# A reordered opening, and two biases as products of a row of ones

## The chip, the cores and the metric

One core of a Trainium2 chip runs the whole program. Its engines work side by side, each through its own list of instructions, and wait for each other on semaphores: TensorE (PE in the profile, with PEld for its weight loads), VectorE (DVE), ScalarE (ACT), GpSimd (POOL), and SyncE (SP), which here issues every DMA. The metric is the device time of one launch in microseconds (us), as the median of several runs.

## The reference

The input x has 4 sequences of 256 rows of 512 numbers (1024 rows in all); a context has 4 times 64 rows. Four blocks follow one another, each added to x and each behind a layer norm:

```
x = x + xattn0(layernorm(x), ctx)   # 32 query heads of 128, 4 key/value heads; keys: x rows and context rows
x = x + ffn0(layernorm(x))          # x @ W_base.T + b_base + routed low-rank experts (top 2 of 8)
x = x + xattn1(layernorm(x), ctx)   # 32 heads, 8 key/value heads; keys: context rows; biases bq, bkv, bo
x = x + ffn1(layernorm(x))          # gate/up/down with 1792 columns
```

Only the first block reads keys and values from x; both attentions read keys and values from the context. All arithmetic is float32.

## The kernel before

Every float32 operand of a matmul is split into two parts, hi (a rounded copy) and lo (the rest), and a product is three matmuls: hi x hi, lo x hi, hi x lo, which stand on lines 1383 to 1385 for nearly all of the kernel. ScalarE writes hi, and VectorE (for some weights GpSimd) subtracts it to get lo.

*The opening (keys and values).* The key and value weights of both attentions come in 12 chunks of 512 KB (`chunks`), into three raw buffers (`kvw_raw`, which lie where the attention's `prob` will be) and, split, into three more (`kvw`, where its `PT` will be). Each chunk gives blocks of products (`kv_blocks`, 48 in all): `kc` and `vT`/`vc` blocks multiply by the context, `kx` and `vx` blocks by the layer-normed x. A block with 256 columns ("narrow") is 12 matmuls of 256 columns; a `kx` block ("wide") is 12 of 512. TensorE's `kv_block(n)` goes through them in order into four banks; ScalarE's `block_out(n)` empties a bank into one of two `kv_val` buffers and writes its hi part into one of four slots of `stage`; VectorE writes the lo part; SP stores the slot into scratch tensors in HBM, with one DMA per part (two for a block, four for `vc`, lines 407 to 425). ScalarE may write a slot again only when the store of the block four before has landed (line 775), and TensorE may use a bank again only when ScalarE has emptied it (line 1397). The layer norm of x is mixed into the first blocks: `ln_stats` and `ln_apply` on VectorE, `ln_std` and `ln_hi` on ScalarE, `ln_T` (transposes) on TensorE, `ln_lo` on VectorE.

*The first attention* goes over 64 steps, one for a pair of heads and a sequence. In step t TensorE makes a piece of Q (from the step's weights `wq`, split by GpSimd from `wq_raw`), the scores of step t-2, the transposes of step t-3, the products with V of step t-4 and with the output weights of step t-6. `stage` lies where Q will be, so ScalarE writes the first Q only when all stores of the opening have landed (lines 829 to 832). The loads of the first K and V are issued by SP between the last stores (`first_loads`, line 476). GpSimd normalises the probabilities (lines 664 and 668); in its program the split of the next `wq` stands ahead of the normalisations of a step.

*The biases.* `b_base` is broadcast to all partitions by a DMA, and GpSimd adds it to x in eight additions (line 685) after the layer norm has read x. `bo` is handled in the same way, with eight additions on VectorE in the steps 3 and 4 of the second ("folded") attention (line 1307), where its pipeline of 32 steps is being filled.

The order of all this is written out by hand; each engine does its own list in order, and SP too, so a DMA behind a waiting DMA waits with it.

## Time and profile before

| | us |
|---|---|
| median of 3 runs | 1417.84 (1417.35 to 1418.2) |
| the profiled execution | 1415.03 |
| its span (first to last instruction) | 1413.2 |
| TensorE busy | 1349.9 (96%) |
| VectorE busy | 872.0 (62%) |
| ScalarE busy | 707.7 (50%) |
| GpSimd busy | 512.1 (36%) |

TensorE is the engine that is nearly always busy. Its granted clock over the span is 0.984 of full speed. Up to 116 us the span holds the opening, to some 792 the first attention, to some 853 the first feed-forward block, to some 1160 the folded attention, and then the second feed-forward block. In the rows below a line of a timeline gives start, duration, engine, line, operation and what it writes and reads; brackets give the idle time of the engine before it and what ended it. "x8" stands for eight in a row that are merged.

### The profile page before, as it was taken

How to read it: one execution, taken by the hardware profiler on the slowest of the kernel's cores; microseconds unless marked ns; L12 is line 12 of the kernel's file. 1: busy time of each engine (PE TensorE's matmuls, PEld its weight loads, DVE VectorE, ACT ScalarE, POOL GpSimd, SP SyncE). 2: the span in 40 equal slices, each digit the busy share in tenths (PEclk: the TensorE clock that was granted, in tenths of full speed). 3: DMA queues.
4: the chain of work that ended last, by engine and by line, in shares of the span. 5: the costliest groups of instructions: out<-in, count | busy, mean ns of one | idle time of the engine just before them, and what ended most of it. 6: DMA issues, size and time to landing. Idle time of an engine off the chain costs nothing.

```text
span 1413.2 us, 25272 instructions
## 1 busy us (share of the span) xinstructions
PE 1349.9 (96%) x7464; PEld 1176.5 (83%) x7464; DVE 872.0 (62%) x1834; ACT 707.7 (50%) x1926; POOL 512.1 (36%) x801
## 2 busy tenths in 40 slices
PE   5997999999999999999999897999999988999998
PEld 4896888888888888888888686899999976888886
DVE  6443666666666666666666768777777786334333
ACT  4544554554545445445445324777667664333332
POOL 0012644455445455454444305555555410001001
PEclk8999999999999999999999999999999999999999
DMA  5686100220002200021000103222223012232331
GB/s 178 210 241 202 38 23 16 67 67 26 26 22 56 62 30 30 32 82 35 15 15 1 60 16 99 80 68 75 73 78 108 19 45 83 96 105 90 96 105 67
DMA packets 82405, 100.21 MB, mean 71 GB/s; under 512 B 15857, under 2 KB 50737, under 8 KB 82225
## 3 DMA queue, kind: packets, MB, share of 16 engines
q1 hardware_dynamic: 82352, 99.57, 22.8%
q8 instruction: 26, 0.43, 0.1%
q14 instruction: 27, 0.21, 0.0%
HBM read 82.70 MB, written 16.84 MB: 70 GB/s over the span
## 4 chain that ended last, share of the span: by engine, by line
PE 88%; DVE 4%; SPq 2%; DMA 2%; ACT 2%; issue 1%; POOL 0%; POOLq 0%; ACTq 0%; DVEq 0%
PE bank L1383 26%; PE bank L1385 26%; PE bank L1384 26%; PE bank L1486 6%; DMA vscr<-arena 2%; PE bank L1516 1%; PE bank L1517 1%; PE bank L1633 1%; DVE xnT_lo L1058 1%; DVE xn L1051 1%; PE bank L1420 1%; SPq L423 1%; DVE xres L1307 1%; PE bank L1626 0%; DVE bn L1037 0%
## 5 line engine op out<-in xcount | busy, mean ns | idle before, releaser
L1383 PE MATMUL bank<-arena 128*128 128x320 f32 (+2 forms) x952 | 344.9, 362 | 12.9 <-DVE arena L1124 6.3
L1385 PE MATMUL bank<-arena 128*128 128x320 f32 (+2 forms) x952 | 339.2, 356 | 0.0
L1384 PE MATMUL bank<-arena 128*128 128x320 f32 (+2 forms) x952 | 338.3, 355 | 0.0
L1117 DVE TENSOR_REDUCE negmax<-bank 128x1 f32<-128x320 f32 x256 | 125.8, 491 | 218.3 <-PE bank L1385 218.2
L843 ACT ACTIVATE arena<-bank 128x384 fp32r<-128x384 f32 x256 | 126.1, 493 | 240.6 <-PE bank L1486 240.3
L1383 PEld LDWEIGHTS bank<-arena 128*128 128x128 f32 x952 | 180.5, 190 | 47.8 <-issue 14.3
L1383 PE MATMUL bank<-xnT_hi,arena 128*128 128x512 f32 x512 | 212.1, 414 | 7.6 <-DVE xnT_lo L1058 6.1
L1384 PEld LDWEIGHTS bank<-arena 128*128 128x128 f32 x952 | 180.8, 190 | 32.2
L1385 PE MATMUL bank<-xnT_lo,arena 128*128 128x512 f32 x512 | 202.1, 395 | 0.0
L1384 PE MATMUL bank<-xnT_hi,arena 128*128 128x512 f32 x512 | 201.9, 394 | 0.0
L1385 PEld LDWEIGHTS bank<-arena 128*128 128x128 f32 x952 | 180.5, 190 | 23.5
L664 POOL TENSOR_SCALAR prob<-prob,rinv 128x64 f32<-128x64 f32 x256 | 81.9, 320 | 286.7 <-DVE rinv L1144 286.7
L1136 DVE TENSOR_TENSOR arena<-bank,arena 128x384 fp32r<-128x384 f32 x256 | 140.9, 551 | 24.3 <-ACT arena L843 24.3
L668 POOL TENSOR_SCALAR prob<-prob,rinv 128x320 f32<-128x320 f32 x256 | 137.5, 537 | 42.5 <-POOL prob L664 42.5
L849 ACT ACTIVATE prob<-bank,negmax 128x320 f32<-128x320 f32 x256 | 134.0, 524 | 5.8 <-DVE negmax L1117 5.8
L1486 PE MATMUL bank<-ident,prob 128*128 128x128 f32 x768 | 125.0, 271 | 0.0
L1383 PE MATMUL bank<-arena,xnT_hi 128*128 128x256 f32 (+1 forms) x384 | 114.5, 298 | 8.8 <-ACT prob L914 5.1
L1383 PEld LDWEIGHTS bank<-xnT_hi,arena 128*128 128x128 f32 x512 | 97.1, 190 | 24.2 <-issue 3.9
L1385 PEld LDWEIGHTS bank<-xnT_lo,arena 128*128 128x128 f32 x512 | 97.0, 189 | 21.1
L1385 PE MATMUL bank<-arena,xnT_hi 128*128 128x256 f32 (+1 forms) x384 | 113.7, 296 | 0.0
L1384 PE MATMUL bank<-arena,xnT_lo 128*128 128x256 f32 (+1 forms) x384 | 113.7, 296 | 0.0
L1384 PEld LDWEIGHTS bank<-xnT_hi,arena 128*128 128x128 f32 x512 | 97.5, 190 | 15.9
(142 smaller groups left out, 2441.0 us busy)
## 6 DMA issues: line engine op xcount, KB each, us to landing
wo_raw<-wo SPq DMA_DIRECT2D x24, 512.0 KB, 3.5
wq_raw<-wq SPq DMA_DIRECT2D x32, 256.0 KB, 2.6
wq_raw<-wq1T SPq DMA_DIRECT2D x32, 256.0 KB, 2.7
prob<-gateT SPq DMA_DIRECT2D x28, 256.0 KB, 3.0
prob<-upT SPq DMA_DIRECT2D x28, 256.0 KB, 3.5
wo_raw<-downT SPq DMA_DIRECT2D x28, 256.0 KB, 2.6
vscr<-arena SPq DMA_DIRECT2D x48, 128.0 KB, 2.1
arena<-kscr SPq DMA_DIRECT2D x16, 320.0 KB, 3.6
```

What stands on the lines that cost most here:

```text
L423: sp.dma_start(vscr0[h:h + 2, 0:S2, z, 2 * part + half, KT - 1, :].rearrange("h p d -> p h d"), st[S2 * half:S2 * half + S2, z].rearrange( ...
L664: pool.tensor_scalar(prob[:, r, keys:keys + S2], prob[:, r, keys - S2:keys], rinv[:, r, 0:1], 1.0, ALU.mult, ALU.mult).then_inc(a.norm, 1)
L668: pool.tensor_scalar(prob[:, r, 0:keys], prob[:, r, 0:keys], rinv[:, r, 0:1], 1.0, ALU.mult, ALU.mult).then_inc(a.norm, 1)
L843: act.activation(PT[:, 0, (k - 3) % 2, 0:nkt, u * P:(u + 1) * P], psT[u % 2][:, 0:nkt * P].rearrange("p (t q) -> p t q", t=nkt), ACT.Copy) ...
L849: act.activation(prob[:, r, 0:keys], psS[u % 2][:, 0:keys], ACT.Exp, bias=negmax[:, r, 0:1], accum_out=rowsum[:, r, 0:1]).then_inc(a.exp, 1)
L1051: dve.tensor_scalar(xn[:, tt % 4, :], xres[:, tt, :], mv[:, tt, 0:1], rstd[:, tt:tt + 1], ALU.subtract, ALU.mult).then_inc(ln_xn, 1)
L1117: dve.tensor_reduce(negmax[:, r, 0:1], psS[u % 2][:, 0:keys], AX, ALU.max, negate=True).then_inc(a.negmax, 1)
L1136: dve.tensor_tensor(PT[:, 1, (k - 3) % 2, 0:nkt, cols], psT[u % 2][:, 0:nkt * P].rearrange("p (t q) -> p t q", t=nkt), PT[:, 0, (k - 3) % ...
L1383: pe.matmul(dst, wT[0], mv_[0], start=first, stop=False)
L1384: pe.matmul(dst, wT[1], mv_[0], start=False, stop=False)
L1385: return pe.matmul(dst, wT[0], mv_[1], start=False, stop=last)
L1486: last = pe.transpose(psT[u % 2][:, kt * P:(kt + 1) * P], prob[:, r, kt * P:(kt + 1) * P], ident[:])
```

## The change

Several edits in one kernel:

- *Head.* The context and the first weight chunk come in halves (context half, weight half, context half, weight half), each split as soon as it is there; the first block starts on the first two. x follows later in SP's list than the head, and the other chunks after and between the pieces of x.
- *Order of the blocks.* A key chunk gives its context blocks first, and the context blocks of the first four chunks are put ahead of and between the x blocks, so that eight context blocks and four x blocks are the first twelve. The layer norm's parts move: its first part stands ahead of the first block's subtraction on VectorE.
- *GpSimd* makes the lo parts of chunks 1 to 3 (VectorE did).
- *One DMA per store* (two for `vc`). For that the scratch tensors and the tile of V have a new layout: K is loaded with two DMAs (x part, context part) and V with three.
- *Early K and V.* All 20 loads of the first group stand behind the store of block 30 (the first of chunk 7). The blocks of chunk 8 and on use staging slots of their own (`stage1`), so that the first Q waits for the stores of blocks 0 to 39 only.
- *Late blocks.* The last four blocks (44 to 47) are made inside the steps 0 to 3 of the attention. The loads of the next Q and output weights still follow behind the last store in SP's list.
- *Biases.* Each bias row is split into hi and lo on two partitions, in the attention, and moved by four DMAs of one row into a tile `brow` that is zero in its other partitions. In the first feed-forward block a matmul of `ones_r` (ones in two rows) by that tile starts each of the eight sums; in the folded attention it starts each of the last eight output sums. The eight additions on GpSimd and the eight on VectorE are gone.

The core of the diff:

```
-        V = carve(2, B, KT, HD)
+        V = carve(B, KT, 2, HD)
...
-                parts = [("kx", 0, 512), ("kc", 0, B * S2), ("kx", 1, 512)] if y == 0 else [("kc", 0, B * S2)]
-                return [(k, h + j, n, w) for j in range(2) for k, n, w in parts]
+                parts = [("kc", 0, B * S2), ("kx", 0, 512), ("kx", 1, 512)] if y == 0 else [("kc", 0, B * S2)]
+                return [(k, h + j, n, w) for k, n, w in parts for j in range(2)]
...
+        kv_blocks = (kv_blocks[0:4] + kv_blocks[8:10] + kv_blocks[4:6] + kv_blocks[10:12] + kv_blocks[6:8]
+                     + kv_blocks[12:])
...
-        kv_stores = [4 if kind == "vc" else 2 for _, kind, _, _, _ in kv_blocks]
+        kv_stores = [2 if kind == "vc" else 1 for _, kind, _, _, _ in kv_blocks]
...
+        split_after = {4: 12, 5: 13, 6: 16, 7: 18, 8: 28, 9: 30, 10: 40, 11: 42}
+        LATE = NB - 4
+
+        def kv_bank(n):
+
+            return psKV[2 + n % 2] if n >= LATE else psKV[n % 4]
+
+        def staged(n, w):
+
+            return stage1[:, :, n % 4, 0:w] if n >= N0 else stage[:, :, n % 4, 0:w]
...
-            sp.dma_start(cT[:], ctxT).then_inc(ctx_in, 16)
-            chunk_in(0)
+            for n in range(4):
+                sp.dma_start(head(n)[1], head(n)[2]).then_inc(head_in[n], 16)
             sp.dma_start(bkv_sb[:], bkv).then_inc(b1_in, 16)
+            x_load(0)
             sp.dma_start(bq_sb[:], bq).then_inc(b1_in, 16)
-            x_load(0)
+            chunk_in(1)
             x_load(1)
-            chunk_in(1)
+            chunk_in(2)
             x_load(2)
             x_load(3)
-            chunk_in(2)
             chunk_in(3)
...
-                    for z in range(2):
-                        sp.dma_start(kscr0[h, :, z, 2 * part:2 * part + 2, 0:L],
-                                     st[:, z].rearrange("p (b k) -> p b k", b=2)).then_inc(done, 16)
+                    sp.dma_start(kscr0[h, :, :, 2 * part:2 * part + 2, :].rearrange("p z b k -> p z (b k)"),
+                                 st).then_inc(done, 16)
...
-                sp.dma_start(K[:, :, b, :].bitcast(F32), kscr0[g, :, :, b, :]).then_inc(a.k_in[b], 16)
-
-            def load_v(g, b):
+                sp.dma_start(K[:, :, b, 0:L].bitcast(F32), kscr0[g, :, :, b, :]).then_inc(a.k_in[b], 16)
+                sp.dma_start(K[:, :, b, L:KEYS].bitcast(F32), kcscr0[g, :, :, b, :]).then_inc(a.k_in[b], 16)
+
+            def load_v(hp, hh, b):
+
+                g = 2 * hp + hh
                 wait(sp, a.pv, B * (PPG * g - 1) + b + 1 if not isinstance(g, int) or g else 0)
-                sp.dma_start(V[:, :, b, 0:KT - 1, :].bitcast(F32), vscr0[g, :, :, b, 0:KT - 1, :]).then_inc(a.v_in[b], 16)
+                sp.dma_start(V[:, b, 0:KT - 1].rearrange("p t z d -> p (t z) d").bitcast(F32),
+                             vscr0[hp, :, b, :, :, hh, :].rearrange("p t z d -> p (t z) d")).then_inc(a.v_in[b], 16)
...
+            for n in range(NB):
                 c = starts(n)
-                if c == 1:
-                    chunk_in(4)
-                if c is not None and 1 <= c < len(chunks) - 4:
-                    chunk_in(c + 4)
+                if c is not None and 1 <= c < len(chunks) - 3:
+                    chunk_in(c + 3)
                 if c == 4:
                     const_loads()
+                    load_wo(0)
                 store(n)
-                if n >= N0 + 2 and n % 2:
-                    first_loads((n - N0 - 2) // 2)
+                if c == 7:
+                    for r in range(4):
+                        sp.wait_ge(kv_stored[r], stored(blocks_through(5), r))
+                    for b in range(B):
+                        load_k(0, b)
+                        load_v(0, 0, b)
...
+            for r in range(4):
+                sp.wait_ge(kv_stored[r], stored(N0, r))
             for dp in range(PPG):
                 load_wq(dp + 1, 0)
                 load_wq(dp + 1, 1)
                 load_wo(dp + 1)
...
+            for c in range(1, 4):
+                pool.wait_ge(kvw_hi, c)
+                pool.tensor_tensor(kvw[:, 1, c % 3, :], kvw_raw[:, c % 3, :], kvw[:, 0, c % 3, :],
+                                   ALU.subtract).then_inc(kvw_split, 1)
...
-            pool.wait_ge(const_in, 16 * 5)
-            for tt in range(NT):
-                pool.wait_ge(ln_xn, NT + tt + 1)
-                pool.tensor_tensor(xres[:, tt, :], xres[:, tt, :], bb_bc[:], ALU.add).then_inc(f0_bias, 1)
...
                             if known and t < 4:
                                 for n in range(4):
-                                    act.wait_ge(kv_stored[n], stored(len(kv_blocks), n))
+                                    act.wait_ge(kv_stored[n], stored(N0, n))
                             act.activation(dst, psQ[kq % 2][:], ACT.Copy).then_inc(a.q_hi, 1)
+                            if known and t < 2:
+                                block_out(LATE + t)
...
+            ln_stats(0, 0)
+            ln_apply(0, 0)
+            for n in range(LATE):
...
-                    if t in (3, 4):
-
-                        if t == 3:
-                            dve.wait_ge(const_in, 16 * 5)
-                            dve.wait_ge(ln_xn, 3 * NT)
-                        for tt in range(4 * t - 12, 4 * t - 8):
-                            dve.tensor_tensor(xres[:, tt, :], xres[:, tt, :], bo_bc[:], ALU.add).then_inc(bo_added, 1)
...
+            def late_block(n):
+
+                if n % 2 == 0:
+                    pe.wait_ge(kvw_split, kv_blocks[n][0])
+                kv_block(n)
...
+                        if known and (t < 2 and u == 3 or t in (2, 3) and u == 1):
+                            late_block(LATE + t)
...
+                pe.matmul(psKV[tt % 4][:], ones_r[:], brow[:, 0, :], start=True, stop=False)
...
+                        biased = known and v >= STEPS1 - B
+                        if biased:
+                            pe.matmul(bank_[:], ones_r[:], brow[:, 1, :], start=True, stop=False)
```

## Rows read from the trace of the kernel before

**Rows 1.** The page, part 1: busy us, share of the span, instructions.

```profile
PE 1349.9 (96%) x7464; PEld 1176.5 (83%) x7464; DVE 872.0 (62%) x1834; ACT 707.7 (50%) x1926; POOL 512.1 (36%) x801
```

**Rows 2.** Windows: stretch, length, busy us by engine, granted clock, DMA share, GB/s.

```profile
0.00:40.00 40.00, 21.91 (x98) 18.41 (x99) 23.89 (x49) 16.86 (x30) 1.36 (x17) 0.83 0.51 178
20.00:30.00 10.00, 6.62 (x19) 5.31 (x20) 8.87 (x20) 3.70 (x8) 0.00 (x0) 0.50 0.15 52
90.00:130.00 40.00, 30.60 (x218) 28.21 (x217) 13.93 (x28) 18.08 (x41) 3.46 (x2) 0.96 0.76 225
128.00:132.00 4.00, 3.19 (x9) 2.75 (x10) 1.75 (x3) 2.32 (x4) 0.00 (x0) 0.50 0.83 254
132.00:136.00 4.00, 4.00 (x20) 3.66 (x19) 1.45 (x5) 1.71 (x5) 1.58 (x4) 0.81 0.89 294
```

**Rows 3.** TensorE's timeline: first products of a narrow, a wide, a narrow block.

```profile
60.22 0.28 PE L1383 MATMUL bank<-cT_hi,arena 128*128 128x256 f32 x1
...
61.66 0.40 PE L1383 MATMUL bank<-xnT_hi,arena 128*128 128x512 f32 x1
...
64.40 0.28 PE L1383 MATMUL bank<-cT_hi,arena 128*128 128x256 f32 x1
```

**Rows 4.** Timeline, opening: context copy, last subtraction, first and 24th product.

```profile
4.43 1.06 ACT L744 ACTIVATE cT_hi<-xn 128x1024 fp32r<-128x1024 f32 x1 [2.40 <-DMA xn<-ctxT]
...
7.61 1.23 DVE L1012 TENSOR_TENSOR arena<-prob,arena 128x1024 fp32r<-128x1024 f32 x1 [0.69 <-ACT arena L754]
...
8.98 0.55 PE L1383 MATMUL bank<-cT_hi,arena 128*128 128x256 f32 x1 [8.98 <-DVE arena L1012]
...
14.03 0.32 PE L1385 MATMUL bank<-cT_lo,arena 128*128 128x256 f32 x1
```

**Rows 5.** GpSimd's 1024-wide subtraction; DVE's additions, next maximum; a wait of TensorE.

```profile
L723 POOL TENSOR_TENSOR arena<-wo_raw,arena x8: 2388/2396/2880, 866.3 to 1116.6; 128x1024 fp32r<-128x1024 f32 x8
...
866.26 6.21 DVE L1307 TENSOR_TENSOR xres<-xres,bo_bc 128x512 f32<-128x512 f32 x4
...
879.92 2.50 DVE L1307 TENSOR_TENSOR xres<-xres,bo_bc 128x512 f32<-128x512 f32 x4
882.45 0.76 DVE L1264 TENSOR_REDUCE negmax<-bank 128x4 f32<-128x256 f32 x2
...
PE bank L1383 <- ACT prob L914: 5.1, 2, 3.4
```

**Rows 6.** Timeline, hand-over: first Q copies, first scores, scores of step 4.

```profile
127.34 1.08 ACT L832 ACTIVATE arena<-bank 128x512 fp32r<-128x512 f32 x2 [9.22 <-DMA vscr<-arena]
...
128.81 0.61 PE L1383 MATMUL bank<-arena 128*128 128x320 f32 x1 [5.49 <-DVE arena L1124]
...
142.37 0.39 PE L1383 MATMUL bank<-arena 128*128 128x320 f32 x1 [0.81 <-DVE arena L1124]
```

**Rows 7.** SP's queue: a store of two DMAs, and loads of V.

```profile
63.39 1.11 SPq L412 DMA_DIRECT2D kscr<-arena  x2
...
119.75 0.60 SPq L446 DMA_DIRECT2D arena<-vscr  x1
120.39 1.26 SPq L448 DMA_DIRECT2D arena<-vscr  x2
```

**Rows 8.** The page, part 6: KB of each DMA, us from issue to landing.

```profile
wq_raw<-wq SPq DMA_DIRECT2D x32, 256.0 KB, 2.6
...
vscr<-arena SPq DMA_DIRECT2D x48, 128.0 KB, 2.1
```

**Rows 9.** GpSimd by line: subtraction for Wq, and the normalisation's two instructions.

```profile
L638 POOL TENSOR_TENSOR arena<-wq_raw,arena x32: 1281/1285/1305, 76.9 to 725.6; 128x512 fp32r<-128x512 f32 x32
...
L664 POOL TENSOR_SCALAR prob<-prob,rinv 128x64 f32<-128x64 f32 x256 | 81.9, 320 | 286.7 <-DVE rinv L1144 286.7
...
L668 POOL TENSOR_SCALAR prob<-prob,rinv 128x320 f32<-128x320 f32 x256 | 137.5, 537 | 42.5 <-POOL prob L664 42.5
```

**Rows 10.** One window of the first feed-forward block, columns as in rows 2.

```profile
840.00:844.00 4.00, 4.00 (x23) 3.36 (x22) 3.60 (x10) 0.29 (x1) 0.00 (x0) 1.00 0.01 2
```

More of the change, by code:

```diff
@@ L127, in build @@
         PT = carve(2, 2, KT, 512)
+        stage1 = carve(2, 4, CW)
         at[0] = 0
@@ L353, in starts @@
             c = kv_blocks[n][0]
-            return c if n == 0 or kv_blocks[n - 1][0] != c else None
-        def ends(n):
-            c = kv_blocks[n][0]
-            return c if n + 1 == len(kv_blocks) or kv_blocks[n + 1][0] != c else None
+            return c if c not in [blk[0] for blk in kv_blocks[:n]] else None
         def blocks_through(c):
-            return sum(len(blocks(k)) for k in range(c + 1))
+            return 1 + max(n for n, blk in enumerate(kv_blocks) if blk[0] == c)
+        split_after = {4: 12, 5: 13, 6: 16, 7: 18, 8: 28, 9: 30, 10: 40, 11: 42}
[4 more added lines that the diff above has]
+            return stage1[:, :, n % 4, 0:w] if n >= N0 else stage[:, :, n % 4, 0:w]
         block = ctx.enter_context(nc.Block())
@@ L512, in _ @@
                 load_wo(dp + 1)
-            with sp.Fori(1, KV0 - 1) as g:
-                group(g, False)
-            group(KV0 - 1, True)
+            group(0, 1, False)
+            group(1, 0, False)
+            group(1, 1, True)
             sp.wait_ge(a0.T, UNITS * STEPS)
@@ L521, in _ @@
             sp.dma_start(lb_raw, lbT).then_inc(f0_in, 16)
+            sp.wait_ge(bias_lo, 1)
+            sp.wait_ge(brow_zero, 1)
+            for n in range(2):
+                for z in range(2):
+                    sp.dma_start(brow[z:z + 1, n, :].bitcast(F32),
+                                 bias_hl[n:n + 1, z, :].bitcast(F32)).then_inc(bias_rows, 16)
             def folded_loads():
@@ L1421, in ln_T @@
                     last.then_inc(ln_T_done, 1)
[L1423 removed]
             pe.wait_ge(ident_done, 1)
[L1425 to L1426 removed]
+            def late_block(n):
+                if n % 2 == 0:
+                    pe.wait_ge(kvw_split, kv_blocks[n][0])
+                kv_block(n)
+            for n in range(LATE):
+                if n == 2:
                     ln_T(0, 0)
+                if n == 4:
                     ln_T(0, 1)
[L1429 to L1430 removed]
+                if starts(n):
+                    pe.wait_ge(kvw_split, starts(n))
                 kv_block(n)
[L1432 to L1433 removed]
+                if n in (6, 7):
+                    ln_T(0, n - 4)
                 g = bias_group(n)
```

232 lines of the change are left out of this document (125 added, 107 removed).

## The prediction

> **What bounds the kernel now.** I read the page's busy line first: TensorE is busy 1349.9 of 1413.2 us [rows 1], so time is won only where TensorE idles or runs at its lower clock. The windows show where: 18.1 us idle in the first 40 us, 9.4 us idle from 90 to 130, and a granted clock of 0.50 from 20 to 30 and from 128 to 132 [rows 2]. From 200 to 770 us the list of waits has no row for TensorE, and the change touches nothing there but load patterns. So three places are priced: the opening, the hand-over to attention (90 to 142 us), and the two bias places around 835 and 870 us.
>
> **Opening.** Both kernels do the same products up to the last wide block of the fourth weight chunk; before, that ends at 64.40 [rows 3]. Of these 64.4 us, 18.1 are idle [rows 2], and the lower clock costs about 6.2: half of the 6.62 busy us between 20 and 30, 2.5 in the first two blocks (24 products from 8.98 to 14.35, where a narrow block of 12 later takes 1.44) [rows 3, 4], 0.4 around 30. The work itself is then 40.1 us.
> After: the first product waits for half the context and half the weights, each with half a copy (0.53) and half a subtraction (0.62); before, the chain was a copy of 1.06 from 4.43 and a last subtraction from 7.61 to a product at 8.98 [rows 4]. The same 512 KB lands first, so I set 6.0 for 8.98; the second halves follow inside the 1.3 us of six slow products. LayerNorm of the first x rows now stands ahead of the first block's store work on DVE, not behind it, and TensorE has eight narrow context blocks to do meanwhile. Of the 9.1 us idle between 9 and 40 I keep 1.7 (bounds 0 and 5). The clock: I let it rise near 17 us, which costs 4.9 (bounds 3 and 10: before, it rose only near 31). Three weight subtractions move from DVE to POOL, where one of 128x1024 takes 2.4 us [rows 5] for 1.23 [rows 4]; they are ready before their blocks, but sit beside DVE. Beside POOL's work DVE's bias additions took 1.55 each (four in 6.21) and later, without it, 0.62 (four in 2.50) [rows 5], so I add 1.0 us. Sum of waste 6.0 + 1.7 + 4.9 + 1.0 = 13.6, and the fourth chunk ends at 53.7: 10.7 us won (bounds 4 and 15).
>
> *Beside that row:* the Trainium skill (page "SBUF — State Buffer", section "Who interferes with whom") states that a DVE instruction with two SBUF inputs and a GpSimd instruction that reads SBUF lock each other out for a whole instruction, whichever came first. The trace agrees in kind (1.55 against 0.62). By the rule alone the three moved subtractions could hold DVE for 3 x 2.4 = 7.2 us instead of the 1.0 in the sum, which is rival B.
>
> **Hand-over to attention.** Before, from 64.40 to the scores of step 4 at 142.37 [rows 6] are 78.0 us. In it SP spends 0.6 us per store or load [rows 7], ScalarE waits 9.22 us for the last store before it may write Q, TensorE waits 5.49 behind that [rows 6], then runs at half clock for some 4.7 us (2.3 lost) [rows 2].
> After, counted from the fourth chunk's end E = 53.7:
> (1) 28 narrow blocks (the last four move into attention): 28 x 1.44 = 40.3, plus four small bias products of 0.36: 41.7.
> (2) One DMA per store takes half of SP's store work away, so stores keep up at 1.44 us per block. But behind the store of block 30 SP now issues all first K and V loads: 4 x (2 + 3) = 20 DMAs at 0.61 = 12.2 us. Block 31's store stands behind them. A narrow block's store issues 1.7 us after its products (61.66 to 63.39) [rows 3, 7], so this one issues 0.5 + 1.7 + 12.2 + 0.5 = 14.9 us after block 30's products end and lands 2.1 later [rows 8]; ScalarE's copy of block 35 needs that staging slot, and the products of block 40 need the bank that ScalarE empties right after. TensorE reaches block 40 after 9 x 1.44 + 0.7 = 13.7 and can go on at 14.9 + 2.1 + 1.2 (ScalarE's copy and its next emptying) = 18.2: 4.5 us wait. An idle of 5.5 us before 128.81 was followed by a clock of 0.50 and then 0.81 [rows 2, 6], so 2.2 more for the slow restart: 6.7 (bounds 0 and 10).
> (3) Q of steps 0 and 1 (2.74 each) with two late blocks under them: 8.4, and no wait for the stores.
> (4) Steps 2 and 3: before, 142.37 - 128.81 = 13.6, with 2.3 for the clock and a 0.81 wait in it; without these and with two late blocks (2.9): 13.4.
> (5) A new wait at step 4: the next Wq load stands on SP behind the store of block 47, the last late block, which TensorE does in step 3. From the end of that block: 1.7 to its store, 0.5 for it, 2.6 for the load [rows 8], POOL's split of Wq, a copy of about 0.6 and a subtraction of 1.29, and, because POOL has that split ahead of the next normalisation, 0.32 + 0.54 [rows 9]: 7.6 and some 0.4 of hand-overs. TensorE has 2.8 us of step 3 left. 5.2 us wait and 2.2 us of slow clock: 7.4 (bounds 2 and 9).
> Sum 41.7 + 6.7 + 8.4 + 13.4 + 7.4 = 77.6 against 78.0: what the halved stores win is handed back in (2) and (5). The early K and V loads win nothing themselves: before, the first scores waited for Q, not for K. So 11.1 us are won by step 4 (bounds 5 and 26).
>
> **Layout of V and K.** In the loop more DMAs per group and smaller pieces; K and V come about three steps ahead of use (over 30 us) and TensorE waits for none: 0.
>
> **First bias (b_base).** POOL's eight additions go. They ran while DVE was still in LayerNorm, and no wait of DVE or TensorE is put down to them: 0. Added: eight products of 512 columns at 0.23 (2.74/12) = 1.8 us, where TensorE is full (4.00 of 4.00) [rows 10]: +1.8 (bounds 0 and 2.2). The four little row loads are issued when the attention ends, and TensorE has all of the router's products to do before it needs them: covered; uncovered they would cost one landing, about 2.
>
> **Second bias (bo).** Eight additions on DVE stand in the filling of the folded attention: 6.21 + 2.50 us [rows 5]. The first group holds the maximum of the first scores until it ends at 872.5, the second holds the next maximum until 882.45, and TensorE waits 5.1 us behind these for ScalarE's exponentials [rows 5]. With the additions gone the next late thing is ScalarE's own chain of exponentials and copies, which then starts earlier; TensorE's work of a step covers part of it. I take 7.5 of the 8.7 (bounds 9 and 4): -7.5. In its place eight products of 0.23 in the last four steps: +1.8 (bounds 0 and 2.2).
>
> **Total** -11.1 + 1.8 - 7.5 + 1.8 = -15.0. The profiled execution took 1415.03 us (span 1413.2 and 1.8 around it): 1400.0. The median of the runs shown, 1417.84, lies 2.8 above it, so I say 1402.8.
>
> **Rivals.** A: the two new waits do not bite, because SP issues faster than 0.61 (its store rows are near 0.45) and POOL's split finds its data. Then (2) and (5) go: 14.1 more, about 1389. For it: TensorE may run four blocks ahead of the stores. Against: the rows of exactly these loads are 0.60 to 0.63 [rows 7].
> B: POOL's subtractions lock DVE out in the opening, and all of it reaches LayerNorm and so TensorE: three times 2.4 [rows 5], 7.2 instead of 1.0, about 1409. For it: 1.55 against 0.62. Against: only DVE work on LayerNorm's way counts, and part of that reads PSUM.
> C, the slower side: the twenty loads in one run back up the DMA rings, so that each holds SP longer than 0.61. Place: the wait at block 40, price 20 us per us of pitch. At 1.4 a load the gain is gone, from about 1.5 the kernel is slower; at 1.6 it ends near 1422. For it: pieces of 256 and 512 bytes where before they had 1 KB and more. Against: 640 KB per 12 us/4 is 210 GB/s, less than the 225 that the stretch 90 to 130 moved at a 0.76 share [rows 2].
> That the new opening does nothing would need x to come later than it is wanted; B's time covers that.
>
> **How the numbers follow.** Forecast 0.62, A 0.17, B 0.15, C 0.06. The forecast's own range is 1396 to 1408. The range 1389 to 1411 reaches to A and past B. 0.2% (2.8 us) is about what a measurement of this kernel can tell from no change. Faster: all of forecast, A and B but a few per cent, 0.93; same 0.04 (B's tail and the mild end of C); slower 0.03.
>
> **What would show it.** First product near 6 us and full clock before 20; last wide block of the fourth chunk near 54. SP: a run of twenty loads near 75 to 90, a ScalarE wait on a store behind it and an idle TensorE of 4 to 5 us before block 40; a second idle of about 5 us, released by POOL's normalisation, at step 4. The folded attention's second maximum about 7 us earlier relative to its start. Wrong would be: no idle at block 40 or step 4 (A), POOL's subtractions beside long DVE rows and a late LayerNorm transpose (B), loads of over 1 us each (C).

## The result, and the profile after

The changed kernel takes **1409.22 us** (median; 1408.36 to 1411.45) against 1418.02 (1417.35 to 1419.23) for the kernel before, timed beside it: a ratio of 0.9938, 95% interval 0.9924 to 0.9953. It is faster by 0.6%, inside the range of 1389 to 1411, but the forecast was 1402.8 with a range of its own of 1396 to 1408: some 6 us of the gain are missing, and the time is the one that rival B had. The profiled execution took 1408.36 us (span 1406.2), 7.0 of span less than before, where the sum said 15.0.

The page's busy line of the changed kernel, to set beside [rows 1]:

```profile
PE 1351.0 (96%) x7480; PEld 1178.7 (84%) x7480; DVE 863.1 (61%) x1826; ACT 708.6 (50%) x1929; POOL 506.0 (36%) x797
```

Sixteen products more, eight GpSimd and eight VectorE additions less, and TensorE's busy time nearly the same. The gain is therefore idle time again, and it has to be looked for by stretches. Windows of the changed kernel, columns as in [rows 2]:

```profile
0.00:40.00 40.00, 28.87 (x172) 25.96 (x173) 27.84 (x60) 22.43 (x43) 9.46 (x21) 1.00 0.65 216
20.00:30.00 10.00, 7.47 (x53) 6.80 (x54) 9.33 (x24) 4.99 (x11) 2.87 (x2) 1.00 0.62 184
90.00:130.00 40.00, 31.89 (x201) 29.43 (x199) 16.64 (x38) 21.81 (x52) 3.40 (x8) 0.91 0.55 168
96.00:104.00 8.00, 4.95 (x26) 4.98 (x27) 2.55 (x6) 4.78 (x12) 0.00 (x0) 0.57 0.85 273
128.00:132.00 4.00, 0.47 (x4) 0.23 (x2) 1.62 (x4) 1.51 (x4) 1.25 (x2) 0.81 0.92 292
132.00:136.00 4.00, 2.13 (x8) 2.02 (x9) 0.49 (x1) 0.31 (x1) 3.10 (x7) 0.50 0.31 105
```

In the opening TensorE works 28.87 of 40 us for 21.91 before, and from 20 to 30 the clock is at its upper level. (That the window from 0 to 40 reads 1.00 as a whole misses the start: narrow products stand 0.21 us apart until 17.9, and 0.12 from there.) Between 90 and 136, where [rows 2] show two weak spots, there are two again: one around 96 to 104 and one at 128 to 136, both idle first and then at a granted clock near 0.5. They are the two new waits. The timeline of the changed kernel, the rows that decide, in order of time:

```profile
6.17 0.55 PE L1428 MATMUL bank<-cT_hi,arena 128*128 128x256 f32 x1 [6.17 <-DVE arena L1050]
...
18.01 2.45 POOL L655 TENSOR_TENSOR arena<-prob,arena 128x1024 fp32r<-128x1024 f32 x1 [4.15 <-ACT arena L779]
...
18.14 2.61 DVE L1067 TENSOR_TENSOR arena<-kv_val,arena 128x256 fp32r<-128x256 f32 x1
...
22.53 0.28 PE L1428 MATMUL bank<-arena,bqs 128*4 128x256 f32 x1 [2.68 <-DVE bqs L1119]
...
54.76 0.60 ACT L797 ACTIVATE kv_val<-bank 128x512 f32<-128x512 f32 x1 [1.46 <-PE bank L1430]
...
82.87 0.59 SPq L463 DMA_DIRECT2D arena<-kscr  x1
...
95.54 0.59 SPq L441 DMA_DIRECT2D vscr<-arena  x1
...
98.21 0.42 ACT L801 ACTIVATE arena<-kv_val 128x256 fp32r<-128x256 f32 x1 [9.63 <-DMA vscr<-arena]
...
99.05 0.55 PE L1428 MATMUL bank<-cT_hi,arena 128*128 128x256 f32 x1 [6.58 <-ACT kv_val L797]
...
126.99 0.53 SPq L439 DMA_DIRECT2D vscr<-arena  x1
127.71 0.96 SPq L454 DMA_DIRECT2D wq_raw<-wq  x2
...
130.66 0.62 POOL L665 TENSOR_SCALAR arena<-wq_raw 128x512 fp32r<-128x512 f32 x1 [6.07 <-DMA wq_raw<-wq]
131.36 1.26 POOL L668 TENSOR_TENSOR arena<-wq_raw,arena 128x512 fp32r<-128x512 f32 x1
...
133.09 0.53 POOL L698 TENSOR_SCALAR prob<-prob,rinv 128x320 f32<-128x320 f32 x1 [0.17 <-POOL prob L694]
...
133.87 0.60 PE L1428 MATMUL bank<-arena 128*128 128x320 f32 x1 [5.40 <-POOL prob L698]
```

Read it as two chains. From 82.87 to 95.54 SP issues nothing but the twenty K and V loads; behind them goes block 31's store; ScalarE, which needs its staging slot, has waited 9.63 us for its landing; TensorE, which needs the bank that ScalarE empties next, 6.58. At 127 the same on a smaller scale: the last late block's store, the Wq load behind it, GpSimd's split, its normalisation, and TensorE after 5.40. The scores of step 4 at 133.87 stand against 142.37 in [rows 6].

To compare kernels I cut each trace at five marks: the start of ScalarE's copy of the fourth chunk's last wide block (54.76 above; 64.60 before), SP's issue of the load of W_base, which stands for the end of the attention, the last addition of the first feed-forward block, the second step's maximum in the folded attention (870.43 here, 882.45 in [rows 5]), and the last addition of the folded attention. The table holds the time between marks in us; what follows the last mark is 238.3 to 239.9 everywhere.

| kernel | opening | hand-over and attention | feed-forward 1 | filling | rest of folded attention | of this, slow clock |
|---|---|---|---|---|---|---|
| before | 64.60 | 719.57 | 67.97 | 30.31 | 292.26 | 1.6 |
| changed | 54.76 | 722.45 | 69.46 | 23.76 | 297.28 | 4.6 |
| kv_spread | 53.66 | 719.71 | 69.44 | 24.00 | 296.00 | 3.2 |
| wq_early | 53.61 | 715.93 | 69.23 | 23.99 | 295.93 | 2.1 |
| bo_ahead | 55.38 | 723.88 | 69.42 | 23.84 | 295.61 | 3.1 |
| open_dve | 54.36 | 723.97 | 69.47 | 23.84 | 295.76 | 3.0 |
| kv_defer | 55.65 | 716.77 | 69.41 | 23.82 | 295.73 | 3.0 |
| best1 | 55.41 | 705.19 | 70.90 | 23.73 | 296.98 | 4.5 |
| bo_dve | 53.23 | 724.10 | 69.50 | 30.31 | 292.31 | 1.6 |
| bq_early | 52.72 | 723.52 | 69.31 | 23.88 | 295.86 | 3.1 |
| best2 | 54.03 | 705.09 | 71.01 | 23.68 | 296.97 | 4.5 |
| best3 | 53.88 | 705.63 | 69.60 | 23.85 | 295.07 | 3.3 |
| bb_pool | 55.64 | 722.48 | 67.15 | 23.41 | 294.38 | 1.7 |
| open_dve_bq | 53.70 | 723.43 | 69.34 | 23.81 | 295.86 | 3.1 |

The last column adds up, over the last 48 us before the last mark, by how much 512-column products start later than 0.228 us after one another where the step is between 0.26 and 0.5; the products at the lower clock start 0.43 apart. Every profile of a kernel that leaves the opening as the change made it is a repeat of that opening: there are eight (all but before, bq_early, best2, best3 and the two open_dve kernels), from 53.23 to 55.65, mean 54.7. Likewise seven leave the hand-over untouched (changed, bo_ahead, open_dve, bo_dve, bq_early, bb_pool, open_dve_bq): 722.45 to 724.10, mean 723.4. Differences between stretches are read against these means.

### The profile page after: what moved, and what is told of

The parts are those of the page before. It is cut to its first block, busy times and chain, and to the rows that moved or that the text cites. A ratio compares the mean times of both kernels' runs of the same rounds, so it can differ in the third digit from the quotient of the medians.

```text
span 1406.2 us, 25138 instructions
## 1 busy us (share of the span) xinstructions
PE 1351.0 (96%) x7480; PEld 1178.7 (84%) x7480; DVE 863.1 (61%) x1826; ACT 708.6 (50%) x1929; POOL 506.0 (36%) x797
## 4 chain that ended last, share of the span: by engine, by line
PE 90%; DVE 3%; DMA 2%; ACT 2%; SPq 1%; issue 1%; POOL 0%; POOLq 0%; ACTq 0%; DVEq 0%
PE bank L1428 27%; PE bank L1430 26%; PE bank L1429 26%; PE bank L1540 6%; PE bank L1574 1%; PE bank L1575 1%; DMA vscr<-arena 1%; PE bank L1693 1%; PE bank L1467 1%; DVE xn L1098 1%; DVE xnT_lo L1105 1%; PE bank L1686 0%; DMA prob<-wk 0%; DVE arena L1067 0%; SPq L473 0%
```

## The experiments

My theory after the first profile: the opening came out as forecast, and the hand-over hands back more than I had priced, at block 40 and at step 4. The rivals were that these idles only move when one is removed, that GpSimd's lock costs more in the opening (rival B), and that the rest was lost at the bo products. Each kernel below is the changed kernel with the edit shown. Ratios are against the kernel before, timed in the same session; the changed kernel's is 0.9938.

**kv_spread: the run of twenty loads taken apart.**

```diff
                 store(n)
-                if c == 7:
...
-                    for b in range(B):
-                        load_k(0, b)
-                        load_v(0, 0, b)
+                if n in (20, 22, 24, 26):
...
+                    load_k(0, (n - 20) // 2)
+                if n in (31, 34, 37, 40):
...
+                    load_v(0, 0, (n - 31) // 3)
```

> The changed kernel with the run of twenty K and V loads taken apart: the two K loads of b follow the stores of blocks 20, 22, 24 and 26, the three V loads of b those of 31, 34, 37 and 40. Theory: the 6.6 us idle before block 40 comes from the store of block 31 standing behind twenty loads, so it falls under 1 us, the granted clock after it (0.55 and 0.60 in 96 to 104) reads 1.00, step 4 starts some 8.5 us earlier (near 125), and the time falls by 8 us, to about 1401. Rival 1: SP is short of time in that stretch whatever the order (each load holds it 0.6 us), the idle only spreads over several blocks; step 4 less than 3 us earlier, 1406 to 1409. Rival 2: the idle goes, but the next stage gives it back (the Wq load behind the last store, or the clock later): 1404 to 1408.

Measured: 1404.79 us, ratio 0.9925 (0.9907 to 0.9943). The 6.6 us idle at block 40 is gone, but the hand-over wins only 3.7 us (719.71 against 723.4). The ratios of this kernel and of the changed one (0.9924 to 0.9953) overlap, so this rests on the stretch. Between theory and rival: a new idle stands where TensorE was full before. Two windows of kv_spread, columns as in [rows 2]:

```profile
80.00:84.00 4.00, 3.40 (x29) 3.13 (x29) 1.89 (x3) 1.25 (x4) 0.00 (x0) 1.00 0.93 233
84.00:88.00 4.00, 1.48 (x12) 1.27 (x11) 0.49 (x1) 1.55 (x3) 0.00 (x0) 1.00 0.98 347
```

And its timeline, SP's, ScalarE's and TensorE's rows:

```profile
81.04 0.59 SPq L399 DMA_DIRECT2D prob<-wkv  x1
...
86.42 1.06 ACT L783 ACTIVATE arena<-prob 128x1024 fp32r<-128x1024 f32 x1 [4.32 <-DMA prob<-wkv]
...
87.80 0.39 PE L1432 MATMUL bank<-arena,xnT_hi 128*128 128x256 f32 x1 [2.52 <-ACT kv_val L801]
```

SP is no longer stuck in one run, but now a weight chunk lands late: ScalarE waits 4.32 us for it and TensorE 2.52 behind ScalarE. The load of that chunk stands behind the eight K loads, which hold SP for 4.8 us. The DMA engines are at 0.93 to 0.98 in these windows, so the bytes of the early loads may be a second limit; the next kernel tells how much of one.

**kv_defer: the same loads put off to where the DMA engines have room.**

```diff
+                for b in {36: (0,), 39: (1,), 44: (2,), 45: (3,)}.get(n, ()):
+                    load_k(0, b)
+                for b in {44: (0,), 46: (1, 2), 47: (3,)}.get(n, ()):
+                    load_v(0, 0, b)
```

> The changed kernel with the twenty K and V loads put off: K of b = 0 to 3 after the stores of blocks 36, 39, 44 and 45, V after those of 44, 46, 46 and 47. Spread but as early as before (kv_spread), they won 3.5 us of the 8.8 that the idle and the slow clock at block 40 cost, with the DMA engines at a 0.9 to 1.0 share from 60 to 88. Theory now: half of that wait was SP's queue, the other half the 2.5 MB themselves, which compete with the stores and weight loads in a stretch that the DMA engines bound; put off to where their share is 0.3, both go: from the fourth chunk's end to step 4 some 72 us (80.3 in the changed kernel, 76.7 with the loads spread), time 7 to 9 us under the changed kernel. Rival: the weight load for which ScalarE waited 3.5 to 4.3 us near 80 is late by itself; the gain stays at 3 to 5 us.

Measured: 1399.28 us, ratio 0.9873 (0.9858 to 0.9888), 10 us under the changed kernel (9 by the ratios; the profiled execution, 1403.37, is the longest of its four). The same windows of kv_defer:

```profile
80.00:84.00 4.00, 4.00 (x36) 3.81 (x35) 1.96 (x3) 1.46 (x4) 0.00 (x0) 1.00 0.93 235
84.00:88.00 4.00, 4.00 (x36) 4.00 (x35) 1.98 (x4) 2.81 (x6) 0.00 (x0) 1.00 0.93 318
```

The rows of the same weight chunk, SP's issue and ScalarE's start on it:

```profile
80.58 0.60 SPq L399 DMA_DIRECT2D prob<-wkv  x1
...
84.89 1.06 ACT L780 ACTIVATE arena<-prob 128x1024 fp32r<-128x1024 f32 x1 [3.37 <-DMA prob<-wkv]
```

And TensorE's timeline, the one long wait that is left in the hand-over:

```profile
128.95 0.60 PE L1429 MATMUL bank<-arena 128*128 128x320 f32 x1 [7.44 <-POOL prob L699]
```

TensorE is full from 76 to 120. The hand-over is 6.6 us shorter (716.77 against 723.4) although the wait at step 4 grew from 5.4 to 7.4, since three V loads now stand ahead of Wq too; without these 2.0 it would be 8.6, the whole price of the wait at block 40 with its slow restart. Of the theory, the gain holds, and the two limits only in part. Counted from the mark that ends the opening, the weight chunk is issued at 27.4 in kv_spread and at 24.9 here, and ScalarE starts on it 5.4 and 4.3 after the issue: of the 3.5 us, 2.4 are SP's queue once more, and 1.1 the way from issue to landing. A high DMA share does not tell either: it is 0.93 in both windows here too, with TensorE full. The Trainium skill (page "Perfetto Trace Analysis", section "What \"DMA-bound\" means") keeps the DMA engines and the issuing sequencer apart as two bounds; in this stretch the rows put most on the sequencer.

**wq_early: the loads of the second Wq and Wo ahead of the late stores.**

```diff
+                if n == LATE:
+                    load_wq(1, 0)
+                    load_wq(1, 1)
+                    load_wo(1)
...
                 store(n)
...
-            for dp in range(PPG):
+            for dp in range(1, PPG):
                 load_wq(dp + 1, 0)
```

> The changed kernel with the second pair's loads of Wq and Wo issued ahead of the stores of the last four blocks, not behind them. Theory: the 5.4 us idle before step 4 is the way of that load behind block 47's store, so step 4 starts 5 us earlier relative to the end of step 2, the clock over 128 to 140 (0.81, 0.50, 0.83) reads 1.00, and the time falls by 5.4 + 2 = 7.4, to about 1402. Rival 1: POOL's split and normalisations are late by themselves; an idle of 2 us or more stays at step 4, gain under 4 us. Rival 2: the gain is made at step 4 and given back at the end of the folded attention, where the clock's state depends on the idle before it: step 4 earlier by 7, the end by under 4.

Measured: 1398.74 us, ratio 0.9873 (0.9854 to 0.9891). TensorE's list of waits has no row for step 4 any more, and from 120 to 140 it is full at the upper clock. The hand-over is 7.5 us shorter (715.93 against 723.4): the forecast's 5.2 + 2.2. Neither rival holds. The median moved 10.5 (9.2 by the ratios), more than lies in the place of the edit; in the profile 1.1 more lies in the opening and 1.3 in the stretch behind the filling, which this edit does not touch.

**bo_ahead: the bo products ahead of the waits.**

```diff
-                        if u == 0:
-                            pe.wait_ge(a.pt_lo, v + 1)
-                            pe.wait_ge(a.vw_lo, 4 * s - 4 * (b % 2))
                         bank_, free = out_bank(2 * v + u, known)
                         wait(pe, a.added, free)
...
                         if biased:
                             pe.matmul(bank_[:], ones_r[:], brow[:, 1, :], start=True, stop=False)
+                        if u == 0:
+                            pe.wait_ge(a.pt_lo, v + 1)
+                            pe.wait_ge(a.vw_lo, 4 * s - 4 * (b % 2))
```

> The changed kernel with the eight bo products issued ahead of the waits for the transposed probabilities, so that they run in TensorE's idle time in the last four steps of the folded attention. There the lead over the kernel before fell from 12.0 to 7.0 us. Theory A: it is the products themselves (0.23 each, 0.43 at half clock), standing behind the last wait of each step; ahead of it they cost nothing: lead at the start of the second FFN 9 or more, time 2 to 3 us less (about 1406.5). Theory B: the loss is the granted clock at the second FFN's first products (0.50 in 1158 to 1164 where before had 1.00), which does not care for 0.2 us products: lead 7 to 8, time within 1 us.

Measured: 1407.12 us, ratio 0.9928 (0.9914 to 0.9942), 1 to 2 us less. The stretch shows why it can't be more. Changed kernel first, two bias products and two gate products:

```profile
1146.96 0.47 PE L1707 MATMUL bank<-brow,ones_r 128*128 128x512 f32 x1 [2.49 <-issue]
...
1149.49 0.63 PE L1707 MATMUL bank<-brow,ones_r 128*128 128x512 f32 x1
...
1158.55 0.79 PE L1428 MATMUL bank<-xnT_hi,arena 128*128 128x512 f32 x1 [2.87 <-DVE xnT_lo L1105]
1159.14 0.63 PE L1429 MATMUL bank<-xnT_hi,arena 128*128 128x512 f32 x1
```

Then bo_ahead:

```profile
1146.33 0.48 PE L1704 MATMUL bank<-brow,ones_r 128*128 128x512 f32 x1
1149.11 0.47 PE L1428 MATMUL bank<-arena,cT_hi 128*128 128x512 f32 x1 [2.30 <-DVE arena L1346]
```

Only one of the eight products finds an idle stretch (its wait falls from 2.49 to 2.30); the others stand where TensorE is full. So the edit cannot show what the products cost (bo_dve, below, does: 2.0), and of the 5.0 us lost behind the filling the larger part, 3.0 in the table's last column, is the clock, as theory B had it. And wq_early, with the very edit of the changed kernel here and the same idle of 2.87 before it:

```profile
1152.41 0.50 PE L1432 MATMUL bank<-xnT_hi,arena 128*128 128x512 f32 x1 [2.87 <-DVE xnT_lo L1109]
1152.74 0.39 PE L1433 MATMUL bank<-xnT_hi,arena 128*128 128x512 f32 x1
```

The granted clock of these two stretches, windows of the changed kernel and then of wq_early:

```profile
1158.00:1162.00 4.00, 3.45 (x8) 2.77 (x9) 2.69 (x6) 1.24 (x2) 0.00 (x0) 0.50 0.29 113
```

```profile
1152.00:1156.00 4.00, 3.59 (x16) 2.97 (x17) 2.69 (x6) 1.25 (x2) 0.00 (x0) 1.00 0.18 62
```

The twelve first gate products take 5.29 us in the changed kernel (all at the lower clock), 2.86 in wq_early, bb_pool and before (none of them), 4.2 to 4.4 in most others, behind waits that agree to 0.01 us in nearly all of them. What the clock takes in this stretch is not set by this edit.

**bo_dve: the second bias as VectorE's additions again.**

```diff
+                    if t in (3, 4):
...
+                        for tt in range(4 * t - 12, 4 * t - 8):
+                            dve.tensor_tensor(xres[:, tt, :], xres[:, tt, :], bo_bc[:], ALU.add)
...
-                        biased = known and v >= STEPS1 - B
+                        biased = False
```

> The changed kernel with the second bias as eight additions of VectorE in the filling of the folded attention again, not as products. The forecast: these additions cost 7.5 us there and the products 1.8, so this is 5.7 us slower, 1415. The traces so far: 6.55 won at the filling, 1.7 lost to the eight products in the last steps and 0 to 2.6 to the clock after them, so 2.3 to 4.9 slower, 1411.5 to 1414. Rival: the additions' cover was as good as the products', within 1 us.

Measured: 1411.13 us, ratio 0.9962 (0.9949 to 0.9976), 1.9 us slower by the medians, 3.4 by the ratios. The ranges of the times overlap, but the stretches put the rival out: the filling is 6.5 longer and the stretch behind it, clock aside, 2.0 shorter. Timeline of VectorE in bo_dve:

```profile
861.57 5.60 DVE L1364 TENSOR_TENSOR xres<-xres,bo_bc 128x512 f32<-128x512 f32 x3
867.10 0.74 DVE L1322 TENSOR_REDUCE negmax<-bank 128x4 f32<-128x256 f32 x2
...
874.61 2.50 DVE L1364 TENSOR_TENSOR xres<-xres,bo_bc 128x512 f32<-128x512 f32 x4
877.14 0.76 DVE L1322 TENSOR_REDUCE negmax<-bank 128x4 f32<-128x256 f32 x2
```

These are the rows of before [rows 5] again (three of the first four additions are shown), and the filling takes 30.31 us to the hundredth, 6.5 more than with products; TensorE's wait for ScalarE's exponentials is back at 5.3 (5.1 in [rows 5]). The rest of the folded attention, with the slow clock taken off, is 290.7 in both kernels without bo products and 292.7 to 292.8 in seven of the eight that have them as the change has them (the eighth, wq_early, is late by 1.5 at 1119 already); in bo_ahead's order it is 292.5. So the eight products cost 2.0.

**bb_pool: the first bias on GpSimd again.**

```diff
+            for tt in range(NT):
+                pool.wait_ge(ln_xn, NT + tt + 1)
+                pool.tensor_tensor(xres[:, tt, :], xres[:, tt, :], bb_bc[:], ALU.add).then_inc(f0_bias, 1)
...
-                pe.matmul(psKV[tt % 4][:], ones_r[:], brow[:, 0, :], start=True, stop=False)
```

> The changed kernel with the first bias (b_base) as GpSimd's eight additions beside the LayerNorm again, not as eight products. The forecast: the additions were hidden (0) and the products cost 1.8, so this is 1.8 us faster, 1407.4. The traces so far: 1.5 us between the end of the attention and the last addition of the feed-forward. Rival: the additions held VectorE's LayerNorm, so taking them back costs as much as the products: no change.

Measured: 1403.47 us, ratio 0.9897 (0.9882 to 0.9913). The feed-forward stretch is 2.3 us shorter (67.15 against 69.46), a little more than eight products; the additions cost nothing that the trace shows. The median moved 5.7, more than that. In the profiles 2.9 of the difference lie in the clock of the last steps (1.7 lost, 4.6 in the changed kernel), where the edit isn't; whether this kernel has that better in every run stays open.

**open_dve, bq_early, open_dve_bq: who delays whom in the opening.** open_dve puts the three weight subtractions back on VectorE; bq_early moves bq's split two blocks up; open_dve_bq does both.

```diff
-            for c in range(1, 4):
-                pool.wait_ge(kvw_hi, c)
-                pool.tensor_tensor(kvw[:, 1, c % 3, :], kvw_raw[:, c % 3, :], kvw[:, 0, c % 3, :],
-                                   ALU.subtract).then_inc(kvw_split, 1)
...
             ln_stats(0, 0)
+            split_chunk(1)
             ln_apply(0, 0)
...
                     ln_lo(0, 0)
+                    split_chunk(2)
...
                     ln_lo(0, 1)
+                    split_chunk(3)
```

```diff
-                if n == 3:
+                if n == 1:
                     act.wait_ge(b1_in, 32)
...
                 if n == 1:
                     ln_stats(0, 1)
+                    dve.wait_ge(bq_hi, 1)
+                    dve.tensor_tensor(bqs[:, 1, :], bq_sb[:], bqs[:, 0, :], ALU.subtract).then_inc(bq_split, 1)
                     ln_apply(0, 1)
...
-                if n == 3:
-                    dve.wait_ge(bq_hi, 1)
-                    dve.tensor_tensor(bqs[:, 1, :], bq_sb[:], bqs[:, 0, :], ALU.subtract).then_inc(bq_split, 1)
```

> The changed kernel with the weight subtractions of chunks 1 to 3 on VectorE, not on GpSimd. Theory (lock): beside GpSimd's 2.4 us subtractions VectorE's own are held (one of 0.42 alone took 2.61, and TensorE waited 2.7 us behind it), so without them the 2.7 us wait goes; VectorE has 3 x 1.23 = 3.7 us more of its own to do, part of it ahead of LayerNorm: end of the fourth chunk between 53 and 55 (54.7 now), time 0 to 1.5 us less. Rival: VectorE's own work is what is late in the opening and GpSimd's help is worth its price; the end of the fourth chunk moves to 56 or later, time 1.5 us more or worse.

> The changed kernel with the split of bq (ScalarE's copy and VectorE's subtraction) issued two blocks earlier, ahead of the second half of LayerNorm's first rows. TensorE waited 1.4 to 3.0 us for it near 20 us. Theory: that wait is the opening's last loose end, so the fourth chunk ends 1.4 to 3 us earlier. Rival: behind it TensorE waits for LayerNorm's rows anyway (the wide blocks need them), so the end of the fourth chunk moves by less than 0.5 us.

> The early split of bq (bq_early) with the weight subtractions of chunks 1 to 3 on VectorE, not on GpSimd. With GpSimd, one VectorE subtraction was held for 1.0 to 2.2 us in each profile, and TensorE waited for bq behind it; with bq early that way is cut. Theory (the lock costs nothing any more): as bq_early or slower by what VectorE has more to do, the fourth chunk's end at 53 to 55 against 52.7, time 0 to 2 us above bq_early. Rival (the lock still delays LayerNorm): the fourth chunk's end before 52.5, time 1 us or more below bq_early.

Measured: 1408.99 us (0.9935, 0.9921 to 0.9950), 1406.86 (0.9929, 0.9916 to 0.9943) and 1404.20 (0.9897, 0.9882 to 0.9912). VectorE's timeline of open_dve:

```profile
17.41 0.42 DVE L1062 TENSOR_TENSOR arena<-kv_val,arena 128x256 fp32r<-128x256 f32 x1
...
18.94 1.22 DVE L1055 TENSOR_TENSOR arena<-prob,arena 128x1024 fp32r<-128x1024 f32 x1
```

Without GpSimd's work the store's subtraction takes 0.42 again, and VectorE spends 1.22 on the weights instead: the two prices are alike, TensorE waits 3.0 us for bq there as well, and the opening ends at 54.36. Then the timeline of bq_early:

```profile
18.00 2.80 POOL L655 TENSOR_TENSOR arena<-prob,arena 128x1024 fp32r<-128x1024 f32 x1 [4.16 <-ACT arena L779]
18.12 0.42 DVE L1067 TENSOR_TENSOR arena<-kv_val,arena 128x256 fp32r<-128x256 f32 x1
...
19.66 1.76 DVE L1067 TENSOR_TENSOR arena<-kv_val,arena 128x256 fp32r<-128x256 f32 x2
```

The wait for bq is gone and the opening ends at 52.72, 2.0 under the mean of the unchanged ones; best2 and best3, with the same edit, end at 54.03 and 53.88. So the early split is worth about 1 us, less than its median says, and between the theory (1.4 to 3) and the rival (under 0.5). Whether GpSimd or VectorE does the weights does not come out: 53.70 with the early split on VectorE, and two medians 2.7 us apart in the other direction, with ranges that overlap (1403.8 to 1408.8 and 1403.4 to 1406.2), and ratios, from two sessions, that do not. This stays open.

**best1, best2, best3: the edits together.** best1 is kv_defer, wq_early and bo_ahead, with the loads of the gate and up scales and of the router's weights put off into the attention; best2 has bq_early besides; best3 puts the four bo products of the last two steps into the idle stretches ahead of them (below, the pair ahead of the first gate product).

```diff
                 if half == 0:
+                    bias_ahead(STEPS1 - 1)
                     pe.wait_ge(ln_lo_done, 3 * NT + NT // 2)
```

> The three edits together (K and V loads put off, Wq and Wo loads ahead of the late stores, bo products ahead of their wait), and the loads of gate and up scales and of the router's weights put off into the attention. Theory: the waits at block 40 and at step 4 are independent, so their gains add: 8 + 9 + up to 1 for the loads, some 1391 to 1393. Rival: they share a cause (SP and the DMA engines late in the same stretch), so the second brings less: 1396 or more.

> The three edits together with the loads put off (best1) and the early split of bq besides. Theory: the opening's wait for bq and the two waits of the hand-over lie in different stretches, so the gain of the early split (2.4 us by the medians, 2 to 3 by the fourth chunk's end) comes on top: 1388.5 to 1389.5. Rival: the chunk loads set the pace of the blocks behind the opening, so what the opening wins is waited for at 60 to 90: 1391.

> As best2, with the four bo products of the last two steps of the folded attention moved into the idle stretches ahead of them (two into the 2.5 us before the last but one, two into the 2.9 us before the first gate product). Theory A (the products' place): 0.6 to 1.5 us less than best2, since four products of 0.23 to 0.43 leave the path. Theory B (the clock): whether the first gate products run at 0.43 or 0.23 us apart depends on how the idle stretches before them fall, and two products in them do not change it reliably: within 1 us of best2, to either side.

Measured: 1391.21 us (0.9814, 0.9800 to 0.9827), 1389.12 (0.9790, 0.9777 to 0.9804) and **1388.12** (0.9782, 0.9769 to 0.9796). Windows of best1 through the hand-over:

```profile
60.00:80.00 20.00, 20.00 (x170) 19.72 (x169) 12.45 (x20) 11.24 (x28) 9.11 (x6) 1.00 0.86 267
80.00:100.00 20.00, 19.90 (x156) 19.11 (x155) 8.82 (x19) 11.23 (x26) 0.00 (x0) 1.00 0.84 264
100.00:120.00 20.00, 20.00 (x129) 18.39 (x128) 11.77 (x28) 15.09 (x37) 7.17 (x14) 1.00 0.80 249
120.00:140.00 20.00, 20.00 (x116) 17.64 (x114) 13.25 (x37) 12.02 (x35) 12.25 (x24) 1.00 0.15 41
```

TensorE is full at the upper clock from 60 to 140. The hand-over is 18.2 us shorter (705.19 against 723.4): 8.6 and 7.5 from the two waits, 1.0 for a small idle of the changed kernel near 70 (18.94 of 20 from 60 to 80) that the put-off loads took away, and 1.1 left over. So the two gains add, and the waits were independent. (In the first feed-forward block best1 and best2 lose some 1.4 us against the others, best3 does not; no run takes that apart.) In best3 the stretch after the filling is 1.9 shorter than in best2, 0.7 of it in products off the path and 1.2 in the clock; the medians differ by 1.0, about what such a comparison can tell. best3 is the best kernel of the study, 2.2% under the kernel before and 1.5% under the change as made. That with the first bias on GpSimd it would gain some 2 us more is likely by bb_pool, and was not run.

## Why the prediction was right or wrong

The direction, the places and both new waits were right; the wait at block 40, the second bias and the clock of the last steps were mis-sized, all three to the same side, and the opening came out by misses that cancel. Gains in the profiled execution are positive:

| step of the forecast | forecast | measured | from |
|---|---|---|---|
| opening | 10.7 | 9.8 | 64.60 to 54.76 |
| hand-over and attention | 0.4 | -2.9 | table, 719.57 to 722.45 |
| first bias | -1.8 | -1.5 | 67.97 to 69.46 |
| second bias, additions gone | 7.5 | 6.5 | 30.31 to 23.76 |
| second bias, eight products | -1.8 | -2.0 | rest without slow clock, 290.7 to 292.7 |
| clock in the last steps | 0 | -3.0 | 1.6 to 4.6 |
| sum | 15.0 | 7.0 | |

**Opening: right in sum, by two misses that cancel.** The first product came at 6.17 (6.0 said). But TensorE idled 11.1 us of the first 40, 5.0 after the first product, where I had kept 1.7 and 1.0 for the lock. In the terms of [rows 3] the end of the opening is 54.6, so with the same 40.1 us of work the clock took about 3.3, not 4.9. A large part of the idle, 2.68, is the wait for bq, behind one VectorE subtraction held for 2.61 us beside GpSimd's (0.42 alone). The Trainium skill (page "SBUF — State Buffer", section "Who interferes with whom") says that the order of issue decides who waits. The rows show both outcomes, but not that order: GpSimd's row starts 0.13 us ahead of VectorE's in the changed kernel and 0.12 in bq_early, and in the first VectorE's grows to 2.61, in the second GpSimd's, from 2.4 to 2.80, with the VectorE subtraction behind it held to 1.42. Of the three overlaps with GpSimd's subtractions only this one held VectorE, for 1.0 to 2.2 us, not the 7.2 of rival B. That B's time, about 1409, is what was measured is chance: without GpSimd's subtractions (open_dve) the time was 1408.99 too. What each of the opening's other edits (the halves, the order of the blocks, the later x) brings was not taken apart.

**Block 40: the mechanism right, the term too small.** I said 4.5 us of wait and 2.2 of clock; measured 6.58 and, by kv_defer, 8.6 in all. TensorE ran out at 92.47; the 13.7 us that I had allowed for its way from block 30 put that block's end at 78.8. From there the store of block 31 issued 16.7 later, not 14.9: SP had a weight chunk's load to issue ahead of block 30's store, and the twenty loads took 12.7. The store landed in 2.6, not 2.1. The loads themselves were priced rightly, 0.6 each, so A's condition and C's both fell away. So the wait had the right parts, and three of them were too small. Against C, I took the share of 0.76 from 90 to 130 in [rows 2] as room to spare, and did not look at the stretch into which the 2.5 MB of K and V move; kv_spread shows that SP itself has little room there. The idle of 1.0 us near 70, in a burst of loads of constants, I had not listed; it is gone in best1, which puts these off. What the halved stores and the late blocks bring by themselves no run shows.

**Step 4: right.** 5.2 + 2.2 said, 5.40 measured, 7.5 by wq_early; POOL's split, its normalisation and the 2.8 us of work left come out in the rows one by one. I put the slow restart before step 4's scores, though; it comes after them, which is why the scores are 8.5 us ahead and the end of the attention 7.0.

**V's and K's layout: right.** TensorE waits for nothing from 200 to 770 in the changed kernel either.

**First bias: right.** 1.8 said; 1.5 against before, 2.3 against bb_pool. The additions were as free as I had said, so this part of the change is a loss.

**Second bias: the next late thing was another.** I took 7.5 of the 8.7 us of work removed, with ScalarE's exponentials as what comes late next; 6.5 came. VectorE's rows of the changed kernel, at the first step's maxima:

```profile
862.53 0.42 DVE L1316 TENSOR_REDUCE negmax<-bank 128x4 f32<-128x256 f32 x1 [1.91 <-PE bank L1686]
864.08 0.43 DVE L1316 TENSOR_REDUCE negmax<-bank 128x4 f32<-128x256 f32 x1 [1.13 <-PE bank L1686]
```

With the additions gone, VectorE gets there early and waits 1.91 and 1.13 us for TensorE's scores. Counted from the mark ahead of the filling, the first maximum comes 4.4 us earlier for 6.2 us of additions, and the second step's another 2.1 for 2.5: most of the missing 2.2 is that first wait. The wait of 5.1 in [rows 5] alone would have been further off than the 7.5.

**Its eight products, and the clock behind them.** The products cost 2.0, nearly as said. But around them TensorE idles three times (2.49, 1.44, 2.87), in nearly all kernels alike, and what the clock then takes, for which I had put 0, swings from 1.6 to 4.6 us between the profiles of kernels that have nearly the same work there. The kernel before had the best case, the changed one the worst. No edit accounts for the 3.0: bo_dve, without the products, lost 1.6, but bb_pool, with them, 1.7. Each kernel has one profiled execution, so whether the kernel or the execution decides stays open.

## What to carry to other kernels

Before moving transfers earlier, ask what stands behind them in the issuing queue and how long it will be held: spread out, these loads held up a weight chunk instead of a store, and data that is due late is best loaded late. A removed piece of work is worth its own length less what its engine then waits for something else (here 8.7 less some 2), so look for what that engine needs next. And each wait after which TensorE starts slow has two prices, the idle and the restart (here 6.6 + 2.0 and 5.4 + 2.1), while small edits beside such places cannot be told from one profile.

## What the hardware showed that I had not expected

The lower clock after an idle stretch is not the same from one profile to the next, even where the waits ahead of it agree to 0.01 us: 0, 6 or 7, or all 12 of the twelve first gate products ran at 0.43 us instead of 0.23, a swing of 2.4 us. In the opening a VectorE subtraction of 128x256 (0.42 us alone) took 2.6, or the one behind it 1.42, beside the same GpSimd subtraction, six and five times in eleven kernels, though GpSimd's row starts 0.12 to 0.13 us ahead each time. With the opening unchanged the wait for bq was 2.7 to 4.0 us in the first case and 1.3 to 2.8 in the second.
